# A fused adaLN transformer layer on one core: another timetable for the work beside the attention heads

## The chip, the cores and the metric

The kernel runs on one core of a Trainium2 chip. Its time is the device time of one execution in microseconds (us); the median of three executions of the kernel before is 2061.69 us (2061.64 to 2063.31). A change is judged by the ratio of the two kernels' times.

## The reference

The layer has batch 4, sequence 1024, width 512, 16 query heads of width 32 that share one key and one value head, and a gated network of inner width 2048, all in fp32. Cut to what matters:

```python
mod = (silu(c) @ wmod).reshape(B, 6, 1, -1)           # shifts, scales and gains, one set per batch element
h = layernorm(x) * (1 + ca) + sa
q, k, v = h @ q_w.T + q_b, h @ k_w.T + k_b, h @ v_w.T + v_b
attn = softmax(causal(q @ k.T / sqrt(32)))            # 16 heads, one k and one v
x = x + ga * ((attn @ v) @ o_w.T + o_b)               # ga kept at least 0.25 from zero
h = layernorm(x) * (1 + cb) + sb
up, gate = fwht(h * SU_ug) @ W_up.T * s, fwht(h * SU_ug) @ W_gate.T * s
x = x + gb * (fwht(silu(gate) * up * SU_dp) @ W_down.T * s2)
```

`fwht` is a Walsh-Hadamard transform over the last dimension.

## The kernel before, in words

Every fp32 product is split in two: a value is rounded to a high part, the rest is its low part, and three matmuls (high-high, high-low, low-high) replace one. TensorE (PE) does the matmuls, ScalarE (ACT) rounds high parts, exponentiates and empties banks, VectorE (DVE) makes low parts and row maxima, GpSimd (POOL) cuts triangles out of the probabilities, SyncE (SP) issues the DMAs.

There are two phases. **Attention** is a loop over 64 steps, one per head: step H works on head n = H mod 16 of batch element b = H div 16. **The network** follows: 128 steps over 8 blocks of 512 rows and 16 tiles of the inner width. The change lies in the attention phase and in the first three network steps.

An attention step has nine units, u = 0 to 8. In a unit PE computes a block of scores (`score`), and ACT exponentiates it. After unit 4 PE multiplies the rest of the head before with the values (`weigh(H - 1, 1)`, 10 matmuls), after unit 8 the first part of this head (`weigh(H, 0)`, 14 matmuls); ACT copies the banks out behind each (`evacuate`), and waits for PE there.

Beside the scores runs **side work**, all through three rotating banks (`side`): the use of a bank waits until the use three places earlier has been emptied. A list made by `side_work(H, heads)` says which side work stands in which unit; all four engines walk through the same list, so it is an order written out by hand. Its kinds are:

- `max`: nine blocks of q.k, one per unit, for the head two steps later; DVE reduces each to row maxima, and negates them behind the ninth. `top` (unit 1) turns the negated maxima of the next head on PE; ACT copies them and SP sends them to the score operand.
- `q`: at the beginning of steps n = 1, 5, 9, 13 PE makes the queries of the next group of four heads (24 matmuls, two halves). The text calls this stretch, in which there is no block to reduce, the **query window**.
- `out`: eight output tiles of the batch element before, 12 + 1 matmuls each; DVE multiplies by the gain (`gained`) and adds the residual (`with_residual`). SP stores each tile and then fetches the residual of the tile after next; there are two buffers of each.
- `rows`: eight transposes of the next batch element's normed rows (ACT `modulate`, DVE `split_rows`), then `kv` twice and `v`.
- `across`, `along`: 16 + 16 tiles in which the down weights are multiplied by the Hadamard matrix during the last third of the phase; ACT fetches, rounds and stores them.
- `turn`, `had`: the first network block's input.

Each group of four heads is finished in four moves. DVE adds and inverts the row sums (`invert_sums`); SP spreads the inverses over all rows through DRAM (`spread_inverses`); DVE adds the two halves of the outputs (`add_halves`), scales them (`scale_group`), ACT rounds them (`round_group`), DVE makes the low part (`split_group`). In the kernel before they stand around the query window: scaling and splitting of the older group, inversion and addition of the newer one.

The next batch element's layer norm runs on DVE (`layer_norm_statistics`, eight tiles), ACT (`layer_norm_deviations`, a Sqrt between exponentials, at n = 6, unit 0), DVE and ACT (`layer_norm_rows`).

In `side_work` a key is either in `units[u]` or in `ends[u]`. PE and DVE treat the two in a row. ACT does not: `side_step(ends[u])` (line 775) stands ahead of `evacuate` (lines 776 to 779), `side_step(units[u])` (line 780) behind it.

## Time and profile before

| | |
|---|---|
| median of three executions | 2061.69 us |
| the profiled execution | 2061.69 us, its span 2059.9 us |
| PE busy | 1983.1 us, 96% of the span |
| DVE busy | 1196.9 us, 58% |
| ACT busy | 791.3 us, 38% |
| POOL busy | 149.3 us, 7% |
| mean granted clock of PE | 0.988 of full speed |
| attention phase | 57.75 to 958.75 us |
| network phase | 958.75 us to the end |

Busy time is that of matmuls, activations and the like, without waits. The profile shows PE at work for nearly the whole span, so the question for any change is where PE stands idle, and for whom it waits. A step of the attention phase begins where PE starts the score block of unit 0; the step's length is the distance to the next such start, so a query window counts to the step before the one that it belongs to.

### The profile page before, as it was taken

The page shows a single profiled execution, that of the slowest core. Times are in us where ns is not written, and L with a number is a line of the kernel's source. Part 1 is how long each engine was busy: PE and PEld are TensorE (multiplying, and loading weights), DVE is VectorE, ACT ScalarE, POOL GpSimd, SP SyncE. Part 2 cuts the span into 40 slices and gives each one's busy share as a digit, 9 for nine tenths or more (in the row PEclk, how much of TensorE's full clock was granted, in tenths as well). Part 3 has the DMA queues.
Part 4 walks back from the last instruction along what each step waited for, and adds up shares of the span by engine and source line. Part 5 has one row for each costly group of instructions (what it writes and reads, how often), then busy time and mean ns, then how long its engine had stood idle before and what let it go on. Part 6 is the DMA issues. An engine that isn't in the chain of part 4 may idle for free.

```text
span 2059.9 us, 26392 instructions
## 1 busy us (share of the span) xinstructions
PE 1983.1 (96%) x9120; PEld 1469.9 (71%) x9120; DVE 1196.9 (58%) x2619; ACT 791.3 (38%) x1334; POOL 149.3 (7%) x522
## 2 busy tenths in 40 slices
PE   6999999999999999888999999999999999999998
PEld 3555666666666556545888888888888888888887
DVE  6678677676767665655555454445554454545434
ACT  3456555555556554455222222222212222222121
POOL 0111121111111111111000000000000000000000
PEclk9999999999999999989999999999999999999999
DMA  7443243333433476743534435334353343443431
GB/s 230 114 109 74 76 128 104 102 89 100 110 106 80 144 227 180 231 166 122 202 133 158 144 128 173 123 123 164 123 173 123 130 167 123 139 148 124 158 127 62
DMA packets 113659, 279.82 MB, mean 136 GB/s; under 512 B 27754, under 2 KB 33130, under 8 KB 113400
## 3 DMA queue, kind: packets, MB, share of 16 engines
q1 hardware_dynamic: 104168, 248.71, 39.0%
q10 hardware_dynamic: 9360, 29.43, 4.1%
q8 instruction: 74, 1.21, 0.2%
q14 instruction: 57, 0.47, 0.1%
HBM read 199.15 MB, written 35.93 MB: 114 GB/s over the span
## 4 chain that ended last, share of the span: by engine, by line
PE 53%; DVE 1%; DMA 1%; ACT 0%; issue 0%; SPq 0%; POOLq 0%; POOL 0%; DVEq 0%; ACTq 0%
PE banks L1266 34%; PE banks L1423 16%; PE banks L1491 1%; PE banks L1365 1%; PE banks L1359 1%; DMA upgate_raw<-in_w_ug 0%; PE banks L1468 0%; PE banks L1321 0%; DMA inverse_sums_dram<-sums 0%; DVE out_sb L1042 0%; DVE out_sb L1033 0%; DMA o_group<-o_raw 0%; PE banks L1334 0%; ACT h_crossed_split L691 0%; ACT probs L772 0%
## 5 line engine op out<-in xcount | busy, mean ns | idle before, releaser
L1266 PE MATMUL banks<-h_t_split,w_ring 128*128 128x512 f32 x3072 | 717.3, 389 | 0.8 <-DVE w_ring L1007 0.8
L1266 PEld LDWEIGHTS banks<-h_t_split,w_ring 128*128 128x128 f32 x3072 | 576.5, 188 | 121.0 <-DVE w_ring L1007 1.2
L708 ACT ACTIVATE silu_gate<-banks,scale_upgate 128x512 f32<-128x512 f32 x128 | 88.3, 690 | 800.6 <-PE banks L1266 800.6
L1423 PE MATMUL banks<-d_ring,y_split 128*128 128x512 f32 x1536 | 370.6, 390 | 0.1
L1015 DVE SCALAR_TENSOR_TENSOR y<-banks,scale_upgate,silu_gate 128x512 f32<-128x512 f32 x128 | 95.9, 749 | 433.4 <-ACT silu_gate L708 433.4
L772 ACT ACTIVATE probs<-banks 128x512 f32<-128x512 f32 x576 | 312.3, 597 | 84.6 <-PE banks L1468 79.3
L1423 PEld LDWEIGHTS banks<-d_ring,y_split 128*128 128x128 f32 x1536 | 287.2, 188 | 59.6 <-DVE y_split L1021 0.5
L1491 PE MATMUL banks<-probs,v_ones 128*64 128x512 f32 (+3 forms) x1536 | 292.4, 518 | 1.4 <-POOL probs L847 1.4
L1321 PE MATMUL banks<-k_stack,q_stacks 96*128 96x512 f32 (+3 forms) x768 | 245.7, 363 | 22.2 <-DVE q_split L889 11.2
L1468 PE MATMUL banks<-q_stacks,k_stack 98*128 98x512 f32 (+3 forms) x768 | 250.3, 368 | 4.9 <-ACT probs L772 4.9
L1491 PEld LDWEIGHTS banks<-probs,v_ones 128*64 128x64 f32 x1536 | 123.1, 142 | 161.7 <-issue 138.1
L847 POOL TENSOR_SCALAR_AFFINE_SELECT probs<-probs 128x128 f32<-128x128 f32 x512 | 147.0, 305 | 806.7 <-ACT probs L772 804.1
L1321 PEld LDWEIGHTS banks<-k_stack,q_stacks 96*128 96x128 f32 x768 | 140.1, 191 | 62.4 <-DVE max_all L868 16.7
L1468 PEld LDWEIGHTS banks<-q_stacks,k_stack 98*128 98x128 f32 x768 | 140.7, 191 | 57.7 <-issue 33.1
L871 DVE TENSOR_REDUCE max_all<-banks 128x1 f32<-128x512 f32 x256 | 165.0, 684 | 4.7 <-PE banks L1321 3.9
L1007 DVE TENSOR_TENSOR w_ring<-upgate_raw,w_ring 128x1024 fp32r<-128x1024 f32 x128 | 156.0, 1219 | 17.9 <-ACT w_ring L700 17.6
L868 DVE CUSTOM_DVE_ANT_0 masked_scores<-banks,mask_row,max_all 128x512 f32<-128x512 f32 (+3 forms) x256 | 132.0, 547 | 58.2 <-PE banks L1321 57.4
L753 ACT ACTIVATE o_raw<-banks 128x512 f32<-128x512 f32 x128 | 76.5, 597 | 206.9 <-PE banks L1491 206.9
L868 DVE CUSTOM_DVE_ANT_0 masked_scores<-banks,mask_row 128x512 f32<-128x512 f32 (+3 forms) x256 | 119.9, 486 | 48.0 <-PE banks L1321 46.7
L700 ACT ACTIVATE w_ring<-upgate_raw 128x1024 fp32r<-128x1024 f32 x128 | 135.1, 1056 | 9.4 <-DMA upgate_raw<-in_w_ug 9.4
L1266 PE MATMUL banks<-h_t_split,qw_group 128*128 128x512 f32 x384 | 92.1, 395 | 5.4 <-DVE h_t_split L898 3.0
L1266 PE MATMUL banks<-ow_split,o_split 128*128 128x512 f32 x384 | 94.4, 394 | 2.2 <-DVE max_all L868 2.1
(122 smaller groups left out, 1249.3 us busy)
## 6 DMA issues: line engine op xcount, KB each, us to landing
upgate_raw<-in_w_ug SPq DMA_DIRECT2D x128, 512.0 KB, 4.2
d_ring<-down_split_dram SPq DMA_DIRECT2D x128, 512.0 KB, 3.3
q_stacks<-q_split SPq DMA_DIRECT2D x192, 128.0 KB, 2.6
o_group<-o_raw SPq DMA_DIRECT2D x128, 128.0 KB, 2.3
x<-in_x SPq DMA_DIRECT2D x32, 256.0 KB, 4.3
o_group<-inverse_sums_dram SPq DMA_DIRECT2D x64, 128.0 KB, 2.7
x_and_residual<-in_x SPq DMA_DIRECT2D x32, 256.0 KB, 4.4
x_dram<-x_and_residual SPq DMA_DIRECT2D x32, 256.0 KB, 2.5
```

The lines of the kernel that those rows point to most:

```text
L700: nc.scalar.activation(wr[g % 2][:, 0], ugr[g % UG_RING][:], ACT.Copy).then_inc(ug_cast, 1)
L772: nc.scalar.activation(pr[:, u, :], score_bank[:, at % SLOTS_SCORE, :], ACT.Exp, scale=SCALE).then_inc(exped, 1)
L847: last = nc.gpsimd.affine_select(out=triangle, in_=triangle, compare_op=ALU.is_ge, fill=0.0, base=0, pattern=[[1, P]], channel_multiplier=-1)
L868: last = nc.vector.tensor_tensor_reduce(out=masked_scores[:, i % 2, col:col + w], in0=part, in1=mask[:, HALF - w:HALF], scale=1.0, scalar= ...
L871: last = nc.vector.tensor_reduce(out, part, AX.X, ALU.max)
L1007: nc.vector.tensor_tensor(wr[g % 2][:, 1], ugr[g % UG_RING][:], wr[g % 2][:, 0].bitcast(F32), ALU.subtract).then_inc(ug_ready, 1)
L1015: nc.vector.scalar_tensor_tensor(out=y[:], in0=up_bank[:, s, :], scalar=sug[:, 0, f:f + 1], in1=sg[:, s, :], op0=ALU.mult, op1=ALU.mult).t ...
L1266: ins = nc.tensor.matmul(out, weights(a, k), moving(m, k), start=(k == 0 and a + m == 0), stop=(last and k == kts - 1 and a == 1))
L1321: last = nc.tensor.matmul(side[:, r, col:col + w], qst[0:96, s, qt * P:(qt + 1) * P], kst[0:96, b % 2, k0:k0 + w], start=True, stop=True)
L1423: last = nc.tensor.matmul(acc[:, t, :], ys[s][:, a, t * P:(t + 1) * P], dr[g % D_RING][:, m, :], start=(f == 0 and a + m == 0), stop=(f == ...
L1468: last = nc.tensor.matmul(score_bank[:, at % SLOTS_SCORE, col:col + w], kst[0:98, b % 2, kt * P:(kt + 1) * P], qst[0:98, s, q0:q0 + w], st ...
L1491: last = nc.tensor.matmul(obank[half * 2 * HD:(half + 1) * 2 * HD, c, q0 - c * HALF:q0 - c * HALF + w], vs[:, b % 2, kt, :], pr[:, u, col: ...
```

## The change

It replaces the timetable of the side work, and puts the parts of a group's finish elsewhere:

- output tiles: two per step at n = 5 to 8 (units 2 and 6, ahead of the unit's `max`) become three per step at n = 3 and 4 and two at n = 5 (units 1, 4, 7, behind the unit's `max`);
- row statistics: eight units in n = 3, 4, 5 become the odd units of n = 4 and 5; the Sqrt stays at n = 6; the normalised rows go from n = 6, 7, 8 to the odd units of n = 7 and 8;
- `rows`: from `ends` at (9: 4, 8), (10: 4, 8), (11: 2, 4, 8), (12: 4) to `units` at (9: 3, 6), (10: 1, 4, 7), (11: 1, 4, 7);
- `kv`, `v`: from n = 13 (units 2, 5, 8) to n = 12 (units 1, 4, 7, behind the `max`);
- folds: both passes begin earlier, `across` in steps 45 to 50 instead of 46 to 52, `along` in steps 52 to 57 instead of 54 to 59;
- the finish of a group: inversion at n = 0, 4, 8, 12, unit 6 (SP spreads the inverses there too, between stores), addition at units 1 and 3 and scaling at units 5 and 7 of the step with the query window, rounding at units 0 and 1 and splitting at units 3 and 6 of the step after it, all of one group; the last group is finished in network steps 0 and 1;
- the first part of head 0 is weighed behind unit 8 instead of unit 6.

The diff, with one or two lines of each table:

```diff
-STATS = {(3, 4): 0, (3, 8): 1, (4, 4): 2, (4, 8): 3, (5, 1): 4, (5, 4): 5, (5, 5): 6, (5, 8): 7}
-OUT_TILES = {5: {2: 0, 6: 1}, 6: {2: 2, 6: 3}, 7: {2: 4, 6: 5}, 8: {2: 6, 6: 7}}
+STAT_STEPS, ROOT_STEP = (4, 5), 6
+OUT_TILES = {3: {1: 0, 4: 1, 7: 2}, 4: {1: 3, 4: 4, 7: 5}, 5: {1: 6, 4: 7}}
...
-            units[u].insert(0, ("out", b - 1, t))
+            units[u].append(("out", b - 1, t))
     if H - n + HEADS < heads:
         for u in range(NU):
             if (n, u) in ROWS:
-                ends[u].append(("rows", b + 1, *ROWS[n, u]))
+                units[u].append(("rows", b + 1, *ROWS[n, u]))
         if n == KV_STEP:
-            units[2].insert(0, ("kv", b + 1, 0))
-            units[5].insert(0, ("kv", b + 1, 1))
-            units[8].append(("v", b + 1))
+            units[1].append(("kv", b + 1, 0))
+            units[4].append(("kv", b + 1, 1))
+            units[7].append(("v", b + 1))
...
 # SyncE
-                if H > 4 and H % 4 == 1:
-                    spread_inverses(H // 4 - 1)
...
-                if b:
-                    for t in OUT_TILES.get(n, {}).values():
+                tiles = OUT_TILES.get(n, {}) if b else {}
+                for u, t in tiles.items():
+                    if u < INVERT_UNIT:
+                        store_tile(b - 1, t)
+                if H and H % 4 == 0:
+                    spread_inverses(H // 4 - 1)
+                for u, t in tiles.items():
+                    if u >= INVERT_UNIT:
                         store_tile(b - 1, t)
...
 # ScalarE
-                if begin and H > 8:
-                    for half in range(2):
-                        round_group(H // 4 - 2, half)
...
-                    if H % 4 == 1 and not begin and u in (6, 7):
-                        round_group(H // 4 - 2, u - 6)
+                    if H > 4 and H % 4 == 2 and u < 2:
+                        round_group(H // 4 - 1, u)
...
 # VectorE, network step g
                 if g == 0:
-                    for half in range(2):
-                        scale_group(ALL // 4 - 2, half)
                     invert_sums(ALL // 4 - 1)
-                if g == 1:
                     for half in range(2):
                         add_halves(ALL // 4 - 1, half)
...
                 weighted(g)
+                if g == 0:
+                    for half in range(2):
+                        scale_group(ALL // 4 - 1, half)
...
 # VectorE, attention step
-                G = H // 4 - 1
-                if H % 4 == 1 and H > 4:
-                    if begin and G:
-                        for half in range(2):
-                            scale_group(G - 1, half)
-                    invert_sums(G)
-                    if begin and G:
-                        for half in range(2):
-                            split_group(G - 1, half)
-                side_step(begin[:1])
-                if begin and H > 4:
-                    for half in range(2):
-                        add_halves(G, half)
-                side_step(begin[1:])
+                side_step(begin)
                 for u in range(NU):
...
+                    if H and H % 4 == 0 and u == INVERT_UNIT:
+                        invert_sums(H // 4 - 1)
+                    if H > 4 and H % 4 == 1 and u in (1, 3):
+                        add_halves(H // 4 - 1, u // 3)
+                    if H > 4 and H % 4 == 1 and u in (5, 7):
+                        scale_group(H // 4 - 1, u // 7)
+                    if H > 4 and H % 4 == 2 and u in (3, 6):
+                        split_group(H // 4 - 1, u // 6)
...
 # TensorE
-                    if u == (PART_ENDS[1] if H else FIRST_WEIGHED):
+                    if u == PART_ENDS[1]:
```

What stands on DVE from the query window of step 21 (b = 1, n = 5) on, in the kernel before. `o_group` in L927 is the scaling, in L917 the addition, `sums` the inversion, `o_split` the low part, `x_and_residual` an output tile, `ln_stats` the statistics, `max_all` the row maxima:

```order
L927 TENSOR_TENSOR o_group<-o_group 128x512 x2
L910 TENSOR_TENSOR sums<-sums 128x32
L911 RECIPROCAL sums<-sums 128x32
L933 TENSOR_TENSOR o_split<-o_group,o_split 128x512 x2
L889 SCALAR_TENSOR_TENSOR q_split<-banks,qb_group,q_split 128x512
L917 TENSOR_TENSOR o_group<-o_group 128x512 x2
L889 SCALAR_TENSOR_TENSOR q_split<-banks,qb_group,q_split 128x512
L868 ISA masked_scores,max_all<-banks,mask_row 128x512
L868 ISA max_all 128x1
L871 TENSOR_REDUCE max_all<-banks 128x1
L255 BN_STATS ln_stats<-x 128x6
L941 TENSOR_TENSOR x_and_residual<-banks,gain_row 128x512
```

And in the changed kernel, in the same step from unit 1 on (L914 is the addition, L940 and L944 the output tile, L252 the statistics, L869 the maxima of units 1 to 4):

```order
L869 TENSOR_REDUCE max_all<-banks 128x1
L940 TENSOR_TENSOR x_and_residual<-banks,gain_row 128x512
L944 TENSOR_TENSOR x_and_residual<-x_and_residual 128x512
L914 TENSOR_TENSOR o_group<-o_group 128x512
L252 BN_STATS ln_stats<-x 128x6
L869 TENSOR_REDUCE max_all<-banks 128x1 x2
L914 TENSOR_TENSOR o_group<-o_group 128x512
L252 BN_STATS ln_stats<-x 128x6
L869 TENSOR_REDUCE max_all<-banks 128x1
L940 TENSOR_TENSOR x_and_residual<-banks,gain_row 128x512
L944 TENSOR_TENSOR x_and_residual<-x_and_residual 128x512
```

The group's instructions have left the stretch ahead of the first maximum and stand between the maxima, in the same units as output tiles and statistics.

What stands on ACT in step 26 (b = 1, n = 10) before, from unit 0 on. `probs` is an exponential, `neg_max_rows` the copy for `top`, `kv` the copy of a `rows` transpose, `o_raw` the copy that waits for the weighing:

```order
L772 ACTIVATE probs<-banks 128x512 x2
L634 ACTIVATE neg_max_rows<-banks 16x128
L772 ACTIVATE probs<-banks 128x512 x3
L609 ACTIVATE kv<-banks,mod 128x512
L753 ACTIVATE o_raw<-banks 128x512
L772 ACTIVATE probs<-banks 128x512 x4
L609 ACTIVATE kv<-banks,mod 128x512
L753 ACTIVATE o_raw<-banks 128x512
```

And in the changed kernel, the same step (`o_split` is the rounding of a group):

```order
L759 ACTIVATE o_split<-o_group 128x512
L770 ACTIVATE probs<-banks 128x512
L635 ACTIVATE neg_max_rows<-banks 16x128
L610 ACTIVATE kv<-banks,mod 128x512
L759 ACTIVATE o_split<-o_group 128x512
L770 ACTIVATE probs<-banks 128x512 x3
L754 ACTIVATE o_raw<-banks 128x512
L610 ACTIVATE kv<-banks,mod 128x512
L770 ACTIVATE probs<-banks 128x512 x3
L610 ACTIVATE kv<-banks,mod 128x512
L770 ACTIVATE probs<-banks 128x512
L754 ACTIVATE o_raw<-banks 128x512
```

In unit 4 the copy of the transpose has moved from ahead of `o_raw` to behind it, there is a third one in the step, and the two roundings stand among the exponentials.

## Rows read from the trace of the kernel before

**Rows 1.** Busy time by stretch: network, steps 34, 45, 58 with 59, 62
```profile
core 0: us, PE busy (x) PEld busy (x) DVE busy (x) ACT busy (x) POOL busy (x), PEclk, DMA share, GB/s
1050.00:1075.00 25.00, 25.00 (x112) 20.72 (x111) 14.74 (x19) 7.94 (x12) 0.00 (x0) 1.00 0.41 147
509.24:518.56 9.32, 9.32 (x52) 5.84 (x50) 6.52 (x22) 5.81 (x12) 2.20 (x8) 1.00 0.33 73
...
660.90:680.75 19.85, 17.59 (x83) 11.50 (x81) 9.63 (x28) 7.29 (x14) 2.20 (x8) 0.91 0.34 84
...
870.44:910.79 40.35, 31.69 (x113) 17.02 (x111) 21.50 (x63) 19.28 (x33) 4.58 (x16) 0.75 0.69 235
931.80:946.91 15.11, 10.59 (x42) 5.32 (x40) 9.54 (x10) 8.47 (x17) 6.33 (x8) 0.77 0.27 71
```

**Rows 2.** Busy time of 3.4 us at a low granted clock, step 13
```profile
246.70:250.10 3.40, 3.40 (x14) 1.42 (x10) 0.53 (x4) 0.00 (x0) 0.00 (x0) 0.51 0.21 43
```

**Rows 3.** Timeline of step 37: engine, instruction, and idle time before it
```profile
541.65 1.28 DVE L917 TENSOR_TENSOR o_group<-o_group 128x512 f32<-128x512 f32 x2
...
548.34 0.69 DVE L941 TENSOR_TENSOR x_and_residual<-banks,gain_row 128x512 f32<-128x512 f32 x1 [2.06 <-PE banks L1334]
...
549.51 1.94 PE L1491 MATMUL banks<-probs,v_ones 128*64 128x512 f32 x10
549.67 1.88 DVE L871 TENSOR_REDUCE max_all<-banks 128x1 f32<-128x512 f32 x3
```

**Rows 4.** Instructions of DVE by shape, 490 to 560 us: the statistics
```profile
L255 DVE BATCH_NORM_STATS2 ln_stats<-x 128x6 f32<-128x512 f32 x8 | 5.5, 684 | 0.0
```

**Rows 5.** Timeline of step 37: SP's issues behind the copy of unit 4
```profile
551.51 0.60 ACT L753 ACTIVATE o_raw<-banks 128x512 f32<-128x512 f32 x1 [1.62 <-PE banks L1491]
...
554.67 0.58 SPq L440 DMA_DIRECT2D x_dram<-x_and_residual  x1
...
555.29 0.44 SPq L429 DMA_DIRECT2D x_and_residual<-in_x  x1
```

**Rows 6.** Page, part 6: KB each and median us from issue to landing
```profile
x_and_residual<-in_x SPq DMA_DIRECT2D x32, 256.0 KB, 4.4
x_dram<-x_and_residual SPq DMA_DIRECT2D x32, 256.0 KB, 2.5
```

**Rows 7.** Timeline of step 6: the Sqrt on ACT, and PE behind it
```profile
138.70 0.59 ACT L772 ACTIVATE probs<-banks 128x512 f32<-128x512 f32 x1
...
142.22 0.60 ACT L772 ACTIVATE probs<-banks 128x512 f32<-128x512 f32 x1
142.71 0.25 ACT L634 ACTIVATE neg_max_rows<-banks 16x128 fp32r<-16x128 f32 x1
143.01 0.50 PE L1321 MATMUL banks<-k_stack,q_stacks 96*128 96x512 f32 x1 [1.88 <-ACT neg_max_rows L634]
```

**Rows 8.** Timeline of step 22: PE at its output tile, beside the Sqrt
```profile
346.22 2.11 PE L1266 MATMUL banks<-ow_split,o_split 128*128 128x512 f32 x8 [1.04 <-DVE max_all L868]
```

**Rows 9.** Timeline of step 26: a transpose of `rows` in unit 4
```profile
411.72 0.78 ACT L609 ACTIVATE kv<-banks,mod 128x512 f32<-128x512 f32 x1 [0.24 <-PE banks L1280]
412.53 0.43 DVE L897 CAST h_t_split<-kv 128x512 fp32r<-128x512 f32 x1 [0.49 <-ACT kv L609]
412.99 0.69 DVE L898 TENSOR_TENSOR h_t_split<-kv,h_t_split 128x512 fp32r<-128x512 f32 x1
...
413.55 0.60 ACT L753 ACTIVATE o_raw<-banks 128x512 f32<-128x512 f32 x1 [1.06 <-PE banks L1491]
```

**Rows 10.** Who PE waited for: us in total, times, longest: the queries
```profile
PE banks L1321 <- DVE q_split L889: 11.2, 15, 0.7
```

**Rows 11.** Timelines of steps 58 and 62: long waits of the last sixteen steps
```profile
877.05 0.73 PE L1353 MATMUL banks<-fold_again,hadamard 128*128 128x512 f32 x2 [3.08 <-DMA fold_again<-down_across_dram]
...
881.24 0.70 DVE L965 BATCH_NORM_STATS2 ln_stats<-x_in 128x6 f32<-128x512 f32 x1 [5.52 <-DMA x_in<-x_dram]
...
941.11 0.80 PE L1468 MATMUL banks<-q_stacks,k_stack 98*128 98x384 f32 x2 [4.36 <-ACT probs L772]
```

## The prediction: what the change does to the time

> **What bounds the kernel now.** I read the busy time by stretch first. In the network PE is busy for all of 25 us and has idle time in none of it, so what the change does must be won or lost in the attention phase [rows 1]. A bare attention step (no side work but its maxima) lasts 9.32 us with PE busy throughout; DVE has 6.52 us of work in it, ACT 5.81 [rows 1]. DVE's spare 2.8 us per step is the quantity to watch, because PE can run only three uses of the side banks ahead of it. PE does the same matmuls in both kernels, so the time changes by what PE waits, and by what its clock does. The second view is the timeline of single steps: a value of DVE or ACT that comes late shows as idle time of PE there. The third is the granted clock: in step 45 PE waits 2.3 us (19.85 less 17.59) at a mean clock of 0.91, and in step 13, its like, a stretch of 3.4 us is granted half the speed, 0.51, with PE busy in all of it; it does 1.7 us less work [rows 1, 2]. Steps 58 and 59 are the worst place: 8.7 us of idle time in 40.35 us and a mean clock of 0.75 [rows 1].
>
> The profiled execution took 2061.69 us, which is also the median; its span is 2059.9, so 1.8 us lie around it, and I leave them as they are. The sum is made against that execution.
>
> **Part 1, three output tiles in a step: +17.7 us.** DVE starts to read a tile at 548.34, is done with both its instructions at 549.67, and needs 0.63 (1.88 for three) for the next block's maximum; PE wants its next side bank for a tile at 549.51, when it has run through three units [rows 3]. In the changed order a tile stands behind the maximum of unit 1 and the next tile's bank is freed by the maximum of unit 2. DVE frees it 1.33 + 0.63 = 1.96 us after it began to read, PE is there after 1.17: a wait of 0.8 us in n = 3. In n = 4 a statistic of 0.68 [rows 4] stands between: 1.4. In n = 5 half an addition of 0.64 (1.28 for two, [rows 3]) stands there too: 2.1. Before, the same tile stood in unit 2 and no tile followed before the weighing.
> The third tile of n = 3 (unit 7) needs the residual that SP fetches behind the store of the first. SP comes to that fetch 3.8 us after ACT's copy of unit 4 (551.51 to 555.29, [rows 5]), and it lands 4.4 later [rows 6]; with 0.69 for the sum (as long as the product, [rows 3]) and 1.3 for the last maximum and the negation DVE has the maxima for `top` 10.2 us after that copy. PE wants them after half a bare step (4.5), a tile (13 matmuls at 0.24, 3.1) and 0.7: 8.3. The wait is 2.0. In n = 4 the same happens, but the query window behind it (24 matmuls, some 5.5 us) covers it, as it covers the inversion in unit 6, for which DVE waits until the last gather has landed.
> Sum: n = 3, 2.8 in three batch elements, 8.4; n = 4, 1.4 twice and 0.8 without statistics, 3.6; n = 5, 2.1 twice and 1.5 in the last, 5.7. Lower bound 5 (the residual lands early, DVE catches up), upper 26 (each third tile costs 4).
>
> **Part 2, the Sqrt loses its cover: +5.6 us.** At n = 6 ACT's exponentials stop from 139.29 to 142.22, 2.9 us, and PE waits 1.9 us at 143.01 and a little before [rows 7]. In steps 22 and 38 an output tile stands there and PE waits only 1.04 [rows 8]. The change takes the tile away, and DVE comes late from n = 5, where in units 5 to 8 it has 3.3 us of maxima, two scalings (1.28), two statistics and their aggregates (2.0): 6.6 us against PE's 5.2, plus its own lag. I take 3.3 us instead of 1.04 in steps 22 and 38, and 1.0 more in step 6: 5.6, between 3 and 9.
> The trace has two table loads and the Sqrt within those 2.9 us [rows 7]. The Trainium skill ("ScalarE: Activation LUTs", What ACT_TABLE_LOAD costs) states 1283 ns for a load and 1380 ns of drain with it for every switch, 2.66 us. Two switches would then hold ACT for 5.3 us, and each uncovered Sqrt would cost some 2.4 us more, 7 us over the three; the trace does not show that drain, and the measurement decides.
>
> **Part 3, the group's moves leave the query window: +6.8 us.** Addition and scaling, 2.56 us, stood where DVE had no blocks; now they stand in the units of the step behind. In a bare step they fit into the spare 2.8 us (n = 1, 13: 0). With two transposes in n = 9 they don't: DVE's 6.5 + 2.6 + 2 x 1.1 is the whole step, and I take 0.6 more than now, in three batch elements, 1.8. Rounding in units 0 and 1 delays ACT's copy for `top` by one instruction of 0.6, of which some 0.45 reaches PE, seven times at n = 2 and 14: 3.2. Step 61 has no query window, so there the inversion in unit 6 waits in the open: the gather is out 3.2 us behind the start of ACT's copy [rows 5] and takes as long to land as a store, 2.5 [rows 6], and DVE then has two maxima left: 1.8. Bounds 0 and 11.
>
> **Part 4, transposes behind the copy: +11.7 us.** In step 26 ACT copies the transpose of unit 4 at 411.72 and `o_raw` at 413.55, which PE's weighing holds back [rows 9]. The change turns the two round: the transpose is copied 0.6 us after the weighing is over, and DVE, which reads it next (1.1 us, [rows 9]), stands idle for some 2 us with the maxima of units 5 and 6 behind it. The transpose of unit 7 wants the bank of unit 5's maximum: DVE has it at about 10.5 us of the step, PE asks at 9.1, a wait of 1.4; the one of unit 4 waits 0.8 for unit 2. The two are 2.2 in n = 10; n = 11, without the splitting and with 0.1 or 0.2 less for each, comes to 1.8; of both I take off 0.1 that such steps may lose now: 2.1 and 1.8: 3.9 in each of three batch elements. Bounds 5 and 17.
>
> **Part 5, keys and values at n = 12: +1.5 us.** They stop waiting at n = 13 (2.3 us, [rows 1], of which 0.75 are the queries', 11.2 in 15 times, and stay, [rows 10]), and begin at n = 12: the second one is copied behind the weighing like the transposes; 0.7 for unit 2's maximum and 1.3 for `v`. 2.0 against 1.5, three times. Bounds -3 and +5.
>
> **Part 6, earlier folds: -10 us.** Steps 58 and 59 lose their six folds. Before, PE waits 3.1 us there for a fetched fold, and DVE stands for 5.5 us at statistics whose input is in transit [rows 11]. Of 8.7 us of waits [rows 1] I keep 4.2: the second Sqrt (as in [rows 7]) and a shorter wait for that input. The clock of 0.75 over 40.35 us is 20 us at half speed; with PE busy in most of it some 8 us are lost, and I give back 4.5. Where folds now stand four to a step (47, 50, 52, 53) waits of 1 to 2 us each appear, about as much as the old dense steps 49 and 54 to 57 lose; I count 1.0 gained. Bounds -22 and -2.
>
> **Part 7, the rest: -1.5 us.** Statistics leave n = 3 of the first batch element and the first weighing moves: -2.5. Step 62 waited 4.4 us for ACT, which waits for DVE [rows 11]; splitting and addition (2.6) no longer stand ahead there, one half split does: -1.7. Four normalised rows per step on ACT at n = 7 and 8 without tiles: +2. At the network's start scaling waits for the inverses ahead of the second weight split: +0.7. Bounds -6 and +5.
>
> **Part 8, the clock elsewhere: +2 us.** New waits of 1.5 us and more appear at n = 3, 5, 6 and perhaps 10 to 12; the waits of n = 13 shrink. A few more stretches like [rows 2], 1.4 us each, some of them spent in waits. Bounds -5 and +14.
>
> **Sum.** 17.7 + 5.6 + 6.8 + 11.7 + 1.5 - 10 - 1.5 + 2 = 33.8. 2061.7 + 33.8 = 2095.5; I predict 2095 us.
>
> **Rivals.**
> *Slack takes it, about 2066.* Each wait on PE also gives DVE time, so waits in a row may be one wait. If parts 1, 3 and 4 (36 us) come to a third, 12, the sum is 9.6, and with a few us more from the clock 4. For it: DVE has only 6.52 us of work in a bare step [rows 1]. Against: these steps are full, and in-order waits behind ACT don't use that slack.
> *Faster, about 2049.* The mechanism is the congestion of steps 57 to 62: transfers, a late block input, the low clock. There lie 8.7 + 4.5 us of waits and, at mean clocks of 0.75 and 0.77 [rows 1], some 10 us of clock. If thinning the folds returns 22 of these 23, and the new waits of parts 1 to 5 come to a quarter of their 43 us, the time is 2061.7 - 22 - 1.5 + 11 = 2049. It decides once the new waits are under 24 us. Against: the Sqrt of step 59 and the exponentials of step 62 don't depend on the folds.
> *Much slower, about 2125.* New waits call low clocks everywhere: part 1 at 26, part 4 at 17 and part 8 at 14 add 26 more, and dense folds at steps 52 and 53 wait for transfers instead of winning.
> *Nothing is done as said.* The orders of both kernels show the moved instructions, so this has no chance of its own.
>
> **How the numbers follow.** 0.70 for the forecast, whose own range is 2078 to 2113; 0.12 for slack, 0.10 for faster, 0.08 for much slower. About 0.2% (4 us) is what can be told from no change. Faster by more: 0.09. Within it: most of the lower half of the slack case, 0.07. Slower: 0.84. The range is 2068 to 2116; it leaves out the faster case, the much slower one and the edge of slack.
>
> **What would show it.** Step lengths by the first score block: n = 3 longer than its 18.3 us of matmuls (9.3 and three tiles) by 2 to 3, n = 5 with a wait of PE of 2 us ahead of its second tile, step 22 with a wait of 2 to 3 for the Sqrt, n = 10 and 11 with some 2 us each ahead of the transposes of units 4 and 7 and DVE idle for `kv` behind the weighing; steps 58 and 59 under 30 us together; the network phase as long as before, to a us. The prediction is wrong if DVE reaches the second tile of n = 5 in time, if the third tile of n = 3 finds its residual there, or if steps 57 to 62 return over 20 us.

## The result: slower by 3.2%, about twice what was predicted

| | before | after |
|---|---|---|
| median | 2062.5 us (2061.64 to 2063.31, 4 runs) | 2127.81 us (2124.63 to 2132.11, 4 runs) |
| the profiled execution | 2061.69 us | 2130.27 us, its span 2128.5 us |
| PE busy | 1983.1 us | 2006.2 us |
| PE idle up to its last matmul | 71.0 us | 116.4 us |
| PE at a low granted clock, to the same point | 47.8 us | 85.3 us |

The ratio is 1.0318, with a 95% interval of 1.0297 to 1.0339: 65.6 us on 2062. The prediction said 2095 us, 2068 to 2116. Its direction held; the time lies 12 us above its range. (The last two rows of the table are sums over the trace: the gaps between matmuls, and the stretches whose granted clock is under 0.9.)

The first line of the page of after, the busy time of each engine: PE is busy 23 us longer than before, though it runs exactly the same matmuls, and that is the first sign of the clock.

```profile
PE 2006.2 (94%) x9120; PEld 1476.2 (69%) x9120; DVE 1198.4 (56%) x2619; ACT 789.5 (37%) x1334; POOL 167.9 (8%) x522
```

Busy time by stretch, kernel before (length, PE, PEld, DVE, ACT and POOL busy, granted clock, DMA share, GB/s): steps 0 to 15, 16 to 31, 32 to 47, and 48 to 57.

```profile
57.75:268.89 211.14, 197.90 (x964) 123.87 (x963) 154.09 (x465) 118.08 (x227) 35.83 (x128) 0.97 0.36 93
268.89:484.25 215.36, 209.26 (x1051) 140.20 (x1049) 153.26 (x446) 120.04 (x230) 35.39 (x128) 0.99 0.39 101
484.25:704.67 220.42, 213.76 (x1059) 141.41 (x1057) 156.13 (x450) 122.56 (x234) 35.38 (x128) 0.99 0.40 106
704.67:870.44 165.77, 153.49 (x713) 98.36 (x711) 108.08 (x288) 80.70 (x154) 22.20 (x80) 1.00 0.66 203
```

The same four stretches of after, and behind them what answers to [rows 1]: steps 58 with 59, step 34, step 45, step 62, and the network. Here and in the windows of other runs below, a window opens up to 0.6 us behind the step's first matmul and closes as much behind the next; its length is the step's own.

```profile
61.22:288.20 226.98, 205.59 (x964) 127.45 (x963) 156.79 (x469) 119.37 (x230) 39.72 (x128) 0.93 0.34 87
288.20:528.13 239.93, 217.17 (x1050) 141.85 (x1049) 153.96 (x446) 118.81 (x232) 41.01 (x128) 0.96 0.34 91
528.13:778.00 249.87, 224.00 (x1066) 143.47 (x1065) 159.35 (x454) 123.80 (x240) 41.30 (x128) 0.97 0.39 106
778.00:952.70 174.70, 157.47 (x716) 100.44 (x715) 108.42 (x288) 81.23 (x156) 24.84 (x80) 0.98 0.67 211
952.70:977.51 24.81, 22.25 (x100) 12.67 (x99) 18.89 (x57) 15.80 (x31) 5.47 (x16) 0.86 0.48 138
...
553.13:563.19 10.06, 9.51 (x51) 5.79 (x50) 8.07 (x26) 6.71 (x16) 2.64 (x8) 1.00 0.30 67
737.49:751.05 13.56, 11.55 (x54) 6.36 (x54) 10.87 (x29) 7.31 (x16) 2.44 (x8) 1.00 0.65 189
...
1002.34:1015.27 12.93, 9.75 (x42) 4.63 (x40) 8.27 (x9) 9.38 (x21) 5.54 (x8) 0.87 0.19 57
1150.00:1175.00 25.00, 25.00 (x112) 20.70 (x111) 10.51 (x15) 5.72 (x8) 0.00 (x0) 1.00 0.22 74
```

The network is untouched, as [rows 1] had it: 112 matmuls in 25 us without a gap. The three whole batch elements are longer by 15.8, 24.6 and 29.5 us, steps 48 to 57 by 8.9; steps 58 and 59 are 15.5 shorter. In each stretch length less PE's busy time gives the idle time: 13.2, 6.1, 6.7 and 12.3 us before, 21.4, 22.8, 25.9 and 17.2 after, and for steps 58 and 59 8.7 before, 2.6 after.

Up to the last matmul the difference splits in three. Idle time: +45.4 us. Clock: half of PE's busy time in the low stretches is lost, 21.8 us before and 40.8 after, so +19.0. What is left of PE's longer busy time, +4.2, I take to be matmuls just behind a wait: a maxima block's takes 0.50 us there and 0.40 in a running stream, and there are some 45 waits more. Together 68.6, which is what the profiled executions differ by.

**The waits.** Whom PE waited for in after (us in total, times, longest):

```profile
PE banks L1310 <- DVE neg_max L879: 15.1, 11, 2.2
PE banks L1249 <- DVE max_all L869: 12.7, 10, 2.0
PE banks L1303 <- DVE q_split L887: 11.2, 15, 0.7
PE banks L1263 <- DVE max_all L866: 11.1, 12, 1.4
PE banks L1263 <- DVE max_all L869: 8.3, 6, 1.4
```

L1310 is `top`, L1249 an output tile or `kv`, L1263 a `rows` transpose, L1303 a maxima block. The queries' 11.2 are as in [rows 10]; the first row is for the negated maxima, and the others are side banks, all of which DVE has late. POOL's 149 us before and 168 now do not matter: PE waits for it once, 1.4 us, in both.

Timeline of after at the end of step 19 (n = 3, its third tile) and the head of step 20:

```profile
338.14 0.44 SPq L426 DMA_DIRECT2D x_and_residual<-in_x  x1
338.62 0.45 SPq L437 DMA_DIRECT2D x_dram<-x_and_residual  x1
...
340.20 0.69 DVE L940 TENSOR_TENSOR x_and_residual<-banks,gain_row 128x512 f32<-128x512 f32 x1 [2.94 <-DMA x_dram<-x_and_residual]
...
341.99 0.69 DVE L944 TENSOR_TENSOR x_and_residual<-x_and_residual 128x512 f32<-128x512 f32 x1 [1.10 <-DMA x_and_residual<-in_x]
...
344.26 0.28 PE L1310 MATMUL banks<-ident,neg_max 128*16 128x128 f32 x1 [1.47 <-DVE neg_max L879]
```

This is the chain of part 1: DVE can't take the third tile until an earlier store has left its buffer (2.94 us), then waits 1.10 more for the residual, and `top` is 1.47 late. In step 21 the second tile waits as forecast (2.1 said, 1.99 measured):

```profile
379.77 2.11 PE L1249 MATMUL banks<-ow_split,o_split 128*128 128x512 f32 x8 [1.99 <-DVE max_all L869]
```

The Sqrt of step 22, which answers to [rows 7] and [rows 8]:

```profile
390.58 1.28 ACT L262 ACT_TABLE_LOAD   x1
391.88 0.30 ACT L262 ACTIVATE ln_rstd<-ln_mean_var,eps 128x8 f32<-128x8 f32 x1
392.08 0.61 ACT L759 ACTIVATE o_split<-o_group 128x512 fp32r<-128x512 f32 x1
392.31 0.28 PE L1310 MATMUL banks<-ident,neg_max 128*16 128x128 f32 x1 [1.96 <-DVE neg_max L879]
392.71 1.28 ACT L770 ACT_TABLE_LOAD   x1
394.01 0.60 ACT L770 ACTIVATE probs<-banks 128x512 f32<-128x512 f32 x1
...
394.81 0.80 PE L1303 MATMUL banks<-k_stack,q_stacks 96*128 96x512 f32 x1 [0.44 <-ACT neg_max_rows L635]
```

PE waits 1.96 and 0.44, together 2.4 where 3.3 were forecast; the longer wait is for DVE, late from step 21. Each table load lasts 1.28 us and the next instruction starts within 0.02: there is no drain behind a load, and the Trainium skill's 2.66 us for a switch ("ScalarE: Activation LUTs", What ACT_TABLE_LOAD costs) is the load of 1.28 alone here.

In step 26, the place of [rows 9], the copy of the transpose now stands behind `o_raw`, and DVE idles 2.21 us for it:

```profile
446.11 0.63 PE L1263 MATMUL banks<-ident,x 128*128 128x128 f32 x4 [1.38 <-DVE max_all L869]
...
448.67 0.60 ACT L754 ACTIVATE o_raw<-banks 128x512 f32<-128x512 f32 x1 [2.51 <-PE banks L1473]
449.17 0.77 ACT L610 ACTIVATE kv<-banks,mod 128x512 f32<-128x512 f32 x1
449.97 0.43 DVE L895 CAST h_t_split<-kv 128x512 fp32r<-128x512 f32 x1 [2.21 <-ACT kv L610]
...
451.94 0.63 PE L1263 MATMUL banks<-ident,x 128*128 128x128 f32 x4 [1.45 <-DVE max_all L866]
```

**The clock.** Stretches of after in steps 20, 22 and 27:

```profile
345.50:348.90 3.40, 3.40 (x10) 2.64 (x10) 0.15 (x1) 0.00 (x0) 0.00 (x0) 0.58 0.45 101
393.30:400.10 6.80, 6.36 (x16) 2.66 (x17) 3.25 (x7) 3.56 (x8) 1.07 (x4) 0.54 0.09 22
468.40:471.80 3.40, 3.40 (x15) 1.72 (x12) 1.89 (x8) 0.18 (x2) 1.03 (x2) 0.59 0.51 116
```

The granted clock is near 0.5, the lower of the two levels (1.2 of 2.4 GHz; these windows lie 0.6 us late, and so take in a little of the higher one): 16 matmuls in 6.8 us, where the network's 112 in 25 us make 30. Each starts within 1.3 us behind a wait: the first two behind the 1.47 of step 20 and the 1.96 of step 22 shown above, the third behind one of 1.45 in step 27. There are eighteen such stretches up to the network in after and ten before, of which [rows 2] is one.

### The profile page after: what moved, and what is told of

Same layout as the page of the kernel before. It is cut to its first block, busy times and chain, and to the rows that moved or that the text cites. A ratio compares the mean times of both kernels' runs of the same rounds, so it can differ in the third digit from the quotient of the medians.

```text
span 2128.5 us, 26393 instructions
## 1 busy us (share of the span) xinstructions
PE 2006.2 (94%) x9120; PEld 1476.2 (69%) x9120; DVE 1198.4 (56%) x2619; ACT 789.5 (37%) x1334; POOL 167.9 (8%) x522
## 4 chain that ended last, share of the span: by engine, by line
PE 51%; DVE 1%; DMA 0%; ACT 0%; issue 0%; SPq 0%; POOLq 0%; POOL 0%; DVEq 0%; ACTq 0%
PE banks L1249 33%; PE banks L1405 16%; PE banks L1347 1%; PE banks L1341 1%; PE banks L1473 0%; DMA o_group<-inverse_sums_dram 0%; DMA inverse_sums_dram<-sums 0%; DVE out_sb L1041 0%; DVE out_sb L1032 0%; DMA o_group<-o_raw 0%; PE banks L1450 0%; PE banks L1316 0%; ACT h_crossed_split L692 0%; ACT probs L770 0%; DVE masked_scores L866 0%
## 5 line engine op out<-in xcount | busy, mean ns | idle before, releaser
L1249 PE MATMUL banks<-h_t_split,w_ring 128*128 128x512 f32 x3072 | 717.3, 389 | 1.6 <-DVE w_ring L1006 1.6
L1249 PEld LDWEIGHTS banks<-h_t_split,w_ring 128*128 128x128 f32 x3072 | 576.4, 188 | 121.9 <-DVE w_ring L1006 2.0
L1473 PE MATMUL banks<-probs,v_ones 128*64 128x512 f32 (+3 forms) x1536 | 298.5, 526 | 1.4 <-POOL probs L845 1.4
L1303 PE MATMUL banks<-k_stack,q_stacks 96*128 96x512 f32 (+3 forms) x768 | 250.7, 370 | 24.7 <-DVE q_split L887 11.2
L1450 PE MATMUL banks<-q_stacks,k_stack 98*128 98x512 f32 (+3 forms) x768 | 253.2, 372 | 3.2 <-ACT probs L770 3.2
L845 POOL TENSOR_SCALAR_AFFINE_SELECT probs<-probs 128x128 f32<-128x128 f32 x512 | 165.5, 342 | 855.9 <-ACT probs L770 855.1
L1303 PEld LDWEIGHTS banks<-k_stack,q_stacks 96*128 96x128 f32 x768 | 142.0, 194 | 67.5 <-DVE max_all L866 14.9
L1450 PEld LDWEIGHTS banks<-q_stacks,k_stack 98*128 98x128 f32 x768 | 142.0, 192 | 54.4 <-issue 31.4
L869 DVE TENSOR_REDUCE max_all<-banks 128x1 f32<-128x512 f32 x256 | 168.6, 684 | 7.4 <-PE banks L1303 6.9
L1249 PE MATMUL banks<-ow_split,o_split 128*128 128x512 f32 x384 | 98.5, 407 | 11.2 <-DVE max_all L869 8.7
L1249 PE MATMUL banks<-h_t_split,qw_group 128*128 128x512 f32 x384 | 95.2, 404 | 7.2 <-DVE h_t_split L896 2.9
```

The costliest lines, as they stand in the source:

```text
L845: last = nc.gpsimd.affine_select(out=triangle, in_=triangle, compare_op=ALU.is_ge, fill=0.0, base=0, pattern=[[1, P]], channel_multiplier=-1)
L869: last = nc.vector.tensor_reduce(out, part, AX.X, ALU.max)
L1249: ins = nc.tensor.matmul(out, weights(a, k), moving(m, k), start=(k == 0 and a + m == 0), stop=(last and k == kts - 1 and a == 1))
L1303: last = nc.tensor.matmul(side[:, r, col:col + w], qst[0:96, s, qt * P:(qt + 1) * P], kst[0:96, b % 2, k0:k0 + w], start=True, stop=True)
L1450: last = nc.tensor.matmul(score_bank[:, at % SLOTS_SCORE, col:col + w], kst[0:98, b % 2, kt * P:(kt + 1) * P], qst[0:98, s, q0:q0 + w], st ...
L1473: last = nc.tensor.matmul(obank[half * 2 * HD:(half + 1) * 2 * HD, c, q0 - c * HALF:q0 - c * HALF + w], vs[:, b % 2, kt, :], pr[:, u, col: ...
```

## The experiments

Each was timed against the kernel before on the same chip. Idle and low-clock time are of its profiled execution, up to the last matmul.

Two things limit what the table can tell. A difference between two runs of it carries the intervals of both: some 6 to 8 us either way among the runs of the change, 4 among those of before (an estimate from the intervals shown). And the clock varies between executions of one kernel: the mean granted clock went from 0.982 to 0.990 in the kernel before and from 0.978 to 0.983 in the change, so the low-clock time of one profile can lie 10 to 25 us off that of another of the same kernel (an estimate: twice the missing share of the span).

| run | median us | ratio, 95% | PE idle | low clock |
|---|---|---|---|---|
| before | 2060.9 to 2063.1 | 1 | 71.0 | 47.8 |
| the change | 2127.8 | 1.0318 (1.0297 to 1.0339) | 116.4 | 85.3 |
| e2 group and tiles | 2106.1 | 1.0217 (1.0191 to 1.0242) | 97.7 | 71.7 |
| e3 `rows` and `kv` | 2095.2 | 1.0166 (1.0145 to 1.0187) | 94.0 | 68.3 |
| e4 old folds | 2136.1 | 1.0375 (1.0346 to 1.0405) | 116.6 | 92.2 |
| e5 copies first | 2113.6 | 1.0250 (1.0224 to 1.0277) | 104.8 | 78.5 |
| e6 fed waits | 2114.6 | 1.0248 (1.0225 to 1.0272) | 80.6 | 37.5 |
| e7 fed elsewhere | 2175.4 | 1.0539 (1.0509 to 1.0570) | 114.7 | 81.9 |
| e8 before, fed | 2052.3 | 0.9955 (0.9940 to 0.9969) | 55.1 | 30.7 |
| e9 before, other folds | 2067.3 | 1.0019 (1.0006 to 1.0033) | 74.3 | 61.4 |
| e10 Sqrt in step 5 | 2118.1 | 1.0269 (1.0247 to 1.0290) | 112.9 | 61.4 |
| e11 before, half fed | 2055.9 | 0.9959 (0.9947 to 0.9972) | 61.4 | 44.4 |
| e12 before, fed more | 2053.2 | 0.9950 (0.9931 to 0.9970) | 48.3 | 13.7 |

### Which part costs what: e2, e3, e4

The group's moves can't be had without the tiles' (at n = 6 the rounding of the next group writes the `o_split` that a late tile would still read), so e2 has both.

```diff
 # e2, against the change
-ROWS, KV_STEP, FOLDS, the lists of rows, kv and v, the first weighing of the change
+those of the kernel before
```

> The kernel before with the group's steps, the output tiles (three in a step), the statistics, the norm rows and the inversion as in the change; the transposes `rows`, `kv`, `v`, the folds and the first weighing stay as before. Theory W+C (each added wait of PE costs itself, and the waits bring low clocks that cost nearly half as much again): the idle time of PE that the change adds in places 2 to 9 of a batch element and in steps 51 to 53 is about 22 us, the low clocks of these places some 7 us more: 2062 + 29 = 2091 us. Rival P (the prices of the prediction: parts 1 to 3, 17.7 + 5.6 + 6.8, with the clock about unchanged, +1): 2093 us, with the low-clock time of before (48 us). The two meet in the total and part in the trace: W+C wants 60 us or more of low clock, P wants about 48. Rival T (most of the 66 us comes from the transposes): 2075 us or less.

+44.7 us. Idle time +26.7, between the 22 of W+C and the 30 of P; low clock 72 us, where rival P wanted 48 and W+C 60 or more. But the total lies 13 above both: each had the idle time within 5 us and the clock (12.0 us) and the restarts (about 4) too small or left out.

```diff
 # e3, against the kernel before
-ROWS = {(9, 4): ..., (12, 4): (1, 3)};  KV_STEP = 13;  ends[u].append(("rows", ...))
+ROWS = {(9, 3): ..., (11, 7): (1, 3)};  KV_STEP = 12;  units[u].append(("rows", ...))
```

> The kernel before with `rows` a unit earlier and in the list that ScalarE copies after its evacuation, `kv` and `v` at place 12, and the loads that belong to them; all else as before. Theory W+C: idle time of PE +25 us (6.3, 6.1 and 6.4 us over two batch elements in places 10 to 12, and the same again in the first), low clock +8 to 10 us: 2096 us. Rival P (parts 4 and 5 at 11.7 + 1.5, the clock unchanged): 2075 us.

+34.2 us, as W+C expected, where parts 4 and 5 had 13.2. Rival P falls. In places 10 to 12 PE waits 19.1 us over batch elements 1 and 2, where it waited 0.7.

```diff
 # e4, against the change
-FOLDS: across at left 19 to 14, along at left 12 to 7
+FOLDS: across at left 18 to 12, along at left 10 to 5
```

> The change with the folds at the places of before. Theory: steps 58 and 59 go back from 24.8 to about 40 us (+15.6), steps 45 to 57 give back 6 to 8: 2128 + 8 = 2136 us. Rival (the earlier folds bring waits of their own that eat all that steps 58 and 59 gain): 2128 us or less. Rival (the prediction's part 6 was right as it stood, 10 us): 2138 us.

2136.1 as the theory had it. By the ratios the earlier folds are worth 11.8 us, by the medians 8.3, with an interval of some 4 to 19 us; the two profiled executions differ by 3.2. The trace shows the split: steps 58 and 59 take 37.6 us with the old folds and 24.8 with the new, 12.8 less (15.6 expected), and steps 45 to 57 206.9 and 215.2, 8.3 more (6 to 8 expected). PE's idle time in the whole program is the same, 116.6 and 116.4 us. So the folds win something, and whether it is the 10 us of part 6 or half of that these runs can't tell.

Within that margin the parts add up: 44.7 + 34.2 - 11.8 = 67.1, against 65.6 measured. These runs show no large interplay. The first two parts cost more than I gave them.

### The transposes: e5

```diff
 # e5, against the change (ScalarE works `ends` off ahead of its evacuation)
-                units[u].append(("rows", b + 1, *ROWS[n, u]))
+                ends[u].append(("rows", b + 1, *ROWS[n, u]))
 # the same for kv (units 1, 4) and v (unit 7)
```

> The change with one thing undone: `rows`, `kv` and `v` stand in the list that ScalarE works off ahead of its evacuation of the output bank (and TensorE at the same unit as in the change). Theory (the transposes wait because ScalarE's copy of the ring buffer stands behind the evacuation): the idle time of places 10 to 12 falls from 19.5 us over two batch elements to 6 or less, three batch elements give 20 us and 5 us of clock: about 2103 us. Rival (the wait is for VectorE's half of the copies, or simply for one more ring buffer in a unit, wherever ScalarE copies): 2123 us or more.

14 us faster than the change, where 25 were expected: the result lies between the theory and its rival. In places 10 and 11 the idle time of two batch elements falls from 13.1 to 5.7 us, in place 12 only from 6.4 to 6.1. Timeline of e5 in step 26, ScalarE, VectorE and PE:

```profile
434.30 0.78 ACT L610 ACTIVATE kv<-banks,mod 128x512 f32<-128x512 f32 x1 [0.46 <-PE banks L1263]
434.97 0.25 ACT L635 ACTIVATE neg_max_rows<-banks 16x128 fp32r<-16x128 f32 x1
435.11 0.43 DVE L895 CAST h_t_split<-kv 128x512 fp32r<-128x512 f32 x1 [1.08 <-ACT kv L610]
435.28 0.50 PE L1303 MATMUL banks<-k_stack,q_stacks 96*128 96x512 f32 x1 [0.84 <-ACT neg_max_rows L635]
...
437.01 0.63 PE L1263 MATMUL banks<-ident,x 128*128 128x128 f32 x4 [0.29 <-DVE max_all L869]
...
441.12 0.63 PE L1263 MATMUL banks<-ident,x 128*128 128x128 f32 x4
```

The last line is unit 7's transpose. It has no wait, where it had 1.45, and starts 9.49 us into the step instead of 11.21: the copy of unit 4 behind the evacuation was the cause of that wait. It was not the cause of unit 4's own. There PE now waits 0.29 instead of 1.38, but the transpose starts 5.38 us into the step in both kernels, because the waiting has moved to unit 2 (0.84 us), where the transposed copy of unit 1 is now ahead of the small copy for `top`. What holds unit 4's transpose in both is DVE, which stands idle for 1.08 us in unit 1 until ACT has copied the transpose that PE made in the same unit, and has the later maxima late by that. So the order on ACT was about half of the waiting in places 10 and 11; the other half goes with a transpose in unit 1. Why place 12 hardly gains stays open.

### Do the waits make the clock low? e6 and e7

The filler is a score matmul of full width, ahead of a unit's own, into the same bank; the real ones write over it.

```diff
 # e6, against the change, in score(H, u); e7 has another FILL and H up to 48
+                for _ in range(FILL.get((H % HEADS, u), 0) if 8 <= H < 48 else 0):
+                    nc.tensor.matmul(score_bank[:, at % SLOTS_SCORE, :], kst[0:98, b % 2, 0:P], qst[0:98, s, 0:HALF], start=True, stop=True)
                 for kt, q0, w, col in UNITS[u]:
```

> The change, and ahead of a unit's scores at the places where TensorE waits for a ring buffer (3,4; 4,1; 4,4; 5,4; 6,1; 10,4; 10,7; 11,4; 11,7; 12,4; 12,7 of a batch element, from step 8 to 47) 3 to 8 more score matmuls into the same score bank, 168 in all, which the real ones write over: work without a result, about 0.22 us each, 37 us in all. Theory C (the low clocks follow TensorE's waits, so the same waits filled with matmuls have none): the fillers lie in the waits, idle time falls by some 30 us, the low-clock time of steps 16 to 47 falls from 31 us to under 12: 2128 + 7 - 12, about 2123 us, between 2110 and 2130, though it does 37 us more work. Rival L (the clock falls by load, or by time, whatever TensorE does in the wait): low-clock time as in the change, 2135 us or more. Rival S (the wait is in truth behind ScalarE, which the later scores hold up): idle time stays, 2150 us or more.

> Control: the change, with 184 such fillers at places where TensorE does not wait (places 0, 7, 8, 14, 15 of a batch element). Theory C: nothing hides them and they fill no wait: 2128 + 184 x 0.22 = 2168 us, low-clock time as in the change (about 85 us to the end of the attention part). Rival: more work anywhere in the neighbourhood lifts the clock: low-clock time under 60 us, 2158 us or less.

With 168 more matmuls the change becomes 13 us faster; with 184 at places without a wait it becomes 48 us slower (40 were expected). PE's lines in e6 at step 26, which answer to the waits of 1.38 and 1.45 above (L1450 is the filler):

```profile
434.83 1.56 PE L1450 MATMUL banks<-q_stacks,k_stack 98*128 98x512 f32 x6
...
436.85 0.63 PE L1263 MATMUL banks<-ident,x 128*128 128x128 f32 x4
...
440.33 1.60 PE L1450 MATMUL banks<-q_stacks,k_stack 98*128 98x512 f32 x6
...
442.68 0.63 PE L1263 MATMUL banks<-ident,x 128*128 128x128 f32 x4 [0.28 <-DVE max_all L866]
```

And batch elements 1 and 2 of e6 as wholes:

```profile
280.89:515.41 234.52, 225.92 (x1116) 151.49 (x1115) 153.88 (x446) 119.81 (x231) 41.49 (x128) 0.99 0.36 93
515.41:762.75 247.34, 235.71 (x1132) 154.68 (x1131) 159.33 (x454) 124.98 (x239) 41.81 (x128) 0.99 0.39 107
```

66 matmuls more in each, and they are 5.4 and 2.5 us shorter than in the change: the idle time went from 22.8 to 8.6 and from 25.9 to 11.6, the granted clock from 0.96 and 0.97 to 0.99, the low-clock time in both together from 30.7 to 10.2 us. Step 26, which had no low clock in the change, lasts 14.6 us with its twelve fillers and without them: they lie wholly in its waits. In the control neither moved (114.7 and 81.9 us in all, against 116.4 and 85.3), and the fillers cost their time, 38 us in the profiled span. The profiled execution of e6 is the fastest of its four, but the others show the same: mean granted clocks from 0.987 to 0.991 in e6, from 0.978 to 0.983 in the change, from 0.977 to 0.981 in the control. Rivals L and S fall: what PE does in the wait decides the clock, and the later scores don't hold ScalarE up.

### The Sqrt: e10

```diff
 # e10, against the change
-  statistics at the odd units of n = 4 and 5; deviations at (6, 0); inverses at (6, 2)
+  statistics at (4: 1, 2, 3, 5, 6, 7) and (5: 1, 2); deviations at (5, 3); inverses at (5, 5)
```

> The change with the statistics in places 4 and 5 up to unit 2, ScalarE's Sqrt in step 5, unit 3, just ahead of the output tile of unit 4, and the inverses behind it, where the change has the Sqrt alone in step 6. Theory (part 2 of the prediction, and its wait calls a low clock): in steps 22 and 38 the waits of 1.95 and 0.44 us go, steps 21 and 37 gain up to 1 us of wait each, and the low clock at the head of place 6 (6.8 us in each) goes: 2128 - 3 - 6, about 2119 us. Rival (the Sqrt costs TensorE the same 2.4 us under a tile): 2126 us or more.

2118.1 as expected. Place 6 of two batch elements waits 1.5 us instead of 4.9 and has no low clock instead of 13.7 us. In step 22 the wait for `top` is 0.65 instead of 1.96:

```profile
385.94 0.28 PE L1310 MATMUL banks<-ident,neg_max 128*16 128x128 f32 x1 [0.65 <-DVE neg_max L879]
```

Part of the low clock came back in place 5 (6.8 us), where the change had none at the same wait of 1.99. The uncovered Sqrt so costs about 10 us, give or take 6, of which only some 4 are idle time.

### Is there a version faster than both? e8, e9, e11, e12

e9 thins the folds of the kernel before; e8, e11 and e12 feed its own waits.

```diff
 # e9, against the kernel before
+FOLDS: across at left 18 (4, 6, 8), 17 to 15 (2, 5, 8), 14 (2, 4, 6, 8); along at 12 (2, 4, 6, 8), 11 to 8 (4, 8), 7 (2, 4, 6, 8)
 # e8, against the kernel before, with the filler above
+FILL = {(6, 2): 3, (6, 3): 8, (8, 1): 5, (8, 2): 7, (13, 8): 6, (29, 8): 6, (45, 8): 6, (57, 4): 5, (57, 8): 4, (58, 4): 13, (58, 8): 6, (59, 2): 12, (59, 8): 3}
```

> The kernel before with its 32 folds at three a step in steps 46 to 50 (left 18 to 14) and 52 to 57 (left 12 to 7), none in steps 58 and 59. Theory: steps 58 and 59 fall from 40.4 us to about 25 as in the change (+8 again for the denser folds in steps 46 to 57): 2061 - 8 = 2053 us. Rival (three folds a step bring waits and a low clock of their own wherever they stand): 2061 us or more.

Missed: 2067.3. Steps 58 and 59 fall to 26.7 us, 13.7 less, and steps 48 to 57 give back 11.3, with 6.5 us more idle time and a low clock of 6.8. The folds' waits go with them. The profiled execution is the slowest of its ten (2070.3 us), so its 61.4 us of low clock are more than is usual for this kernel.

> The kernel before with 84 fillers of the same kind at its own longest waits (step 6, 8, 13, 29, 45, 57, 58, 59). Theory C: the low clocks of steps 6, 8, 13, 29, 45 (3.4 us each) and of steps 58 and 59 (20.5 us) go, which gives up to 16 us; of the 18 us of fillers some 4 stick out: 2061 - 12 = 2049 us, between 2044 and 2058, a kernel faster than before by doing more. Rival L: 2064 us or more with about 48 us of low clock.

10 us faster than before with 84 matmuls more. The wait of 1.18 in step 29 is the plainest place; PE there in the kernel before, and in e8:

```profile
458.38 0.45 PE L1468 MATMUL banks<-q_stacks,k_stack 98*128 98x384 f32 x2
460.00 0.50 PE L1321 MATMUL banks<-k_stack,q_stacks 96*128 96x256 f32 x2 [1.18 <-DVE max_all L868]
```

```profile
458.26 1.58 PE L1468 MATMUL banks<-q_stacks,k_stack 98*128 98x512 f32 x6
459.68 0.39 PE L1470 MATMUL banks<-q_stacks,k_stack 98*128 98x384 f32 x2
459.91 0.49 PE L1321 MATMUL banks<-k_stack,q_stacks 96*128 96x256 f32 x2
...
867.04:901.91 34.87, 31.70 (x145) 20.52 (x145) 21.94 (x64) 19.02 (x34) 4.39 (x16) 0.95 0.79 272
```

Counted from the step's own start (445.40 with the fillers, 445.52 without) the maxima block starts at 14.51 and 14.48 us: the fillers lie in the wait and delay nothing. The low clock behind it is gone, in this step and in 6, 8, 13 and 45. The last row is steps 58 and 59: 34.9 us at 0.95, where [rows 1] has 40.35 at 0.75. All ten executions have the higher clock, 0.991 to 0.996 against 0.982 to 0.990 before. In the profiled execution the attention phase is 13.4 us shorter, but the network 3.7 us longer: near its start PE waits 2.92 us for DVE's split of the weights instead of 0.77, with 3.4 us of low clock behind, and these runs do not show why.

> The kernel before with the fillers of the run that fed its waits cut to half: 40 in place of 84, at the same places. Theory C with any feeding enough: the low clocks stay away as with 84, and less of the filler sticks out: 2050 us or less. Rival (only a wait filled to its end keeps the clock): low clocks in 13, 29, 45, 58 and 59 come back in part: 2056 to 2060 us.

> The kernel before with 133 fillers: the 84, a few changed, and 47 more at waits of 0.8 to 1.1 us that had no low clock (steps 3, 22, 38, 49, 54 to 56). Theory C: nothing to win there, the fillers lie in the waits: 2052 us, within 3. Rival (each wait, even without a low clock, costs a slow restart that the filler saves): 2047 us or less. Rival (fillers in short waits stick out): 2056 us or more.

With 40 fillers the low clock stays in steps 8, 29, 45, 58 and 59 (17 us in the last two), and the median is 2055.9; by the ratios e11 and e8 can't be told apart, by the trace the rival of e11 holds. e12 (it has 125 fillers; the 133 of its expectation is a miscount) comes to 2053.2, the same as e8, with no low clock left outside steps 0 and 62 and the network's start: nothing more to win at waits without one. e8 or e12 is the fastest kernel measured here, half a per cent ahead of the kernel before.

## Why the prediction was right in direction and half the size

Its sum was 33.8 us on the profiled execution, and 68.6 came. Step by step:

- **What bounds the kernel.** Right: the network did not move, the gain and the loss are PE's waits for side banks in the attention phase, with DVE and the order on ACT behind them, and the clock. "PE does the same matmuls" held.
- **Part 1, three tiles, 17.7.** Right in size. Idle time in n = 3, 4, 5 of batch elements 1 and 2 rose by 12.1 us, and by 5.1 in the last (in e4, whose folds are those of before): 17.2. The two chains were as told: 0.70, 1.30 and 1.99 for the second tile (0.8, 1.4 and 2.1 said); the late `top` was 1.2 to 1.5 plus 0.33 (2.0 said), and it began with a store to be waited for as well as the residual. It falls into the head of n = 4, so n = 3 itself is only 1.2 us longer than its matmuls, not 2 to 3.
- **Part 2, the Sqrt, 5.6.** 2.4 us of wait instead of 3.3, 3.1 us of idle time in all. As idle time it was oversized; with its low clock it cost about 10 (e10).
- **Part 3, the group's moves, 6.8.** Not separable on the chip. In the trace n = 9 has 0.63 us more idle time in each of three batch elements (0.6 said), though with the old places of `rows`, in e2, it is 1.1; step 61 waits 2.6 (1.8 said). At n = 2 and 14 PE waits 0.2 to 0.55 (0.45 said), but not for ACT's small copy: in step 30 it waits 0.11 for DVE's negated maxima and 0.44 for its first maximum. The copy holds PE up in e2 (0.39 in step 30). That the size came out is luck.
- **Parts 4 and 5, transposes, `kv` and `v`, 13.2.** Wrong: e3 measures 34.2, of which 23 is idle time. The mechanism was right for unit 7, and the term too small. For each batch element n = 10 waits 3.15 (2.1 said), n = 11 3.05 (1.8), n = 12 3.2 (2.0). I priced the waits ahead of units 4 and 7 and left out the 0.4 ahead of unit 1's; I had the one of unit 4 at 0.8 and it is 1.38, with DVE held 1.08 us by the copy in unit 1, which e5 shows and which I had not counted; and the second half of the keys waits 1.35 (0.7 said), `v` 1.56 (1.3 said).
- **Part 6, folds, -10.** Not refuted by the medians and ratios (8 and 12 us, within 4 to 19), with another make-up than I gave: against the kernel before steps 58 and 59 fell by 15.5, more than expected, but against e4 steps 45 to 57 lose 8.3, where I had counted a gain of 1.
- **Part 7, -1.5.** Step 62 waits 0.50 and 2.52 instead of 4.36, -1.3 (1.7 said); the network's start +0.8 (0.7 said). The first four steps lose 1.1 us of idle time (2.5 said), and the normalised rows of n = 7 and 8 cost nothing (2 said), so that the two misses cancel. The start of the program is 2.9 us longer, with two low-clock stretches; such stretches come and go between kernels which are alike there (none in e10, which starts as the change does, three in e8, which starts as the kernel before): nothing the change did.
- **Part 8, the clock elsewhere, +2.** This is the step that failed most. With the 4.5 us that part 6 counted on, I had the clock at 2.5 us gained; it lost 19.0. I took "a few more stretches" because in the kernel before most waits under 1 us had none, and did not ask what share of all waiting brings one. That share was there to read: 71.0 us of idle time and 47.8 of low clock in one trace, 0.67 us for each. For the added waits of e2, e3 and the change it is 0.89, 0.89 and 0.83.
- **Not priced:** restarts behind some 45 more waits, 4.2 us.

Against the forecast the idle time was 9.1 us too small (45.4 against 36.3 when the clock is taken out of the sum), about what parts 4 and 5 alone were short of (23 against 13.2, while the misses of the other parts cancel), the clock 21.5, the restarts 4.2: 34.8, which is the difference between 33.8 and 68.6. The rival "much slower" (2125, 0.08) named this mechanism. It had part 8 at 14 us and the end nearly right, but it took much of the rest from dearer tiles, which did not come. By what the trace of before showed it deserved far more of the chance, and the upper end of the range should have held that clock together with the upper bounds of the transposes.

## What to carry to other kernels

A wait of the engine that bounds has two prices: its own length, and the low clock that it brings. Where a trace of the kernel has both, read how much low-clock time stands for each us of waiting, and put half of it on top of every wait that a change adds; here 1 us of added wait cost 1.5 (68.6 for 45.4; 1.6 in e2 and 1.4 in e3). The same can be had back: in e6 and e8 matmuls without a use paid for themselves where they filled waits with a low clock behind; the added ones of e12, in waits without one, won nothing more. And in a ring of banks, count the added use in every unit from the first on: here the copy made in unit 1 set the wait in unit 4.

## What the runs showed of the hardware that I had not expected

- PE's clock falls in a stretch that is over 90% busy. In batch element 1 PE is busy 217 of 240 us and has 17 us at the lower level, behind waits of 1.4 to 2.0 us each. The Trainium skill describes this as PE idling briefly and often between groups of matmuls ("TensorE: Matmul & The Clock Gate", A second HAM failure mode: psum-queue depth-cycling); the runs agree, and e6 and e8 show the cure.
- The same wait has a low clock behind it in one kernel and not in the next: the 1.99 us of step 21 has none in the change and in e4, and one in e2, e5 and e10. Much of it recurs: e4 and the change are alike up to step 44 and have their stretches at the same places (n = 4, 6, 11, 12; 6, 11, 12 of batch elements 1 and 2), 1.3 us apart. But it is not fixed by the program either, as the mean granted clock of the kernel before differs from execution to execution (0.982 to 0.990). I can't say which wait will bring one; the sum over a batch element is steadier (14 to 17 us in the change, e4 and e2).
- Whether a half-filled wait keeps the clock depends on the place: with 3 instead of 6 fillers step 13 kept it, steps 29 and 45 did not (e11).
